# Three moves in the instruction queues of a gated-delta attention stage: a score product ahead of the output product, the last inverse step behind the output projection, a normalization behind a convolution

## The chip, the cores and the metric

The kernel runs on one core of a Trainium2 chip. The metric is device time in microseconds (us), from one launch of the whole program. The core has five engines that work from queues of their own, each in its written order: TensorE (PE in the profile, its weight loads are PEld), VectorE (DVE), ScalarE (ACT), GpSimd (POOL) and SyncE (SP), which issues the transfers. They wait for each other by semaphores.

## The reference

Input is `x` of 8 sequences, 256 tokens, 256 features, float32. Two layers follow, each a chain of residual sublayers: a latent attention, a second attention and a feed-forward part. The change touches only the second attention of the first layer. It is a gated delta rule with 16 heads of key and value size 128:

```python
def step(S, inp):
    qt, kt, vt, at, bt = inp
    err = jnp.einsum('bhvk,bhk->bhv', S, kt) - vt
    S = at[..., None, None] * S - bt[..., None, None] * err[..., None] * kt[:, :, None, :]
    o = jnp.einsum('bhvk,bhk->bhv', S, qt)
    return (S, o)
```

q, k and v are projections that went through a causal convolution of 4 taps over the tokens and a SiLU. The output `o` of each head is normalized over its 128 values (mean and variance), multiplied by a sigmoid gate, projected to 256 features and added to `x`.

## The kernel before

The sublayer (`delta_sublayer`) cuts the work into 64 units. A unit u is one group of 4 heads (`GH`) and one chunk of 128 tokens: 8 sequences x 4 groups x 2 chunks. Even units are the first chunk of a group, odd units the second. The recurrence inside a chunk becomes a triangular 128x128 inverse per head, which is made by repeated squaring in `step_pe(u, 0)` to `step_pe(u, 5)`. Each step is a few dozen 64x64 matmuls, and ACT copies each result back (`step_act`) before the next step can start. `corner_pe`, `corner_act`, `join_pe` and `join_act` then make the missing 64x64 block. With that the inverse of unit u is complete, and both `step_pe(u + 1, 0)` and `y_pe(u)` wait for `join_act(u)`.

Between the steps PE runs other work, by an order that is written out by hand in one loop for each engine. In the loop's round u, e = u - 1 is the unit whose outputs are being finished:

- `y_pe(e)` multiplies the inverse by the values, and `y_act` copies it out. `kk_pe(u + 1)` makes the key by key scores of the next unit, from which `nT_dve(u + 1)` and, much later in the round, `n_pe(u + 1)` follow.
- `project_pe` runs four times in a round (rounds q to q + 3 of the projections for the next group). `evacuate_act` copies each out, in most rounds with three instructions of which the last writes `raw` and signals. `taps_dve(G, r)` waits for that signal and adds the three other taps with six instructions on DVE, and `sigmoid_act` and `silu` follow.
- `o_pe(e)` makes the output of 4 heads. `o_stats_dve(e)` takes its mean and variance, POOL makes the reciprocal root (`o_rstd_pool`, L1532, tile `d_o_rs`), `o_normal_dve(e)` (L1539, tile `d_o_n`) applies both, `oT_pe(e)` (L1547) transposes it, `oT_act(e)` (L1553) applies weight and bias, `og_pool(e)` (L1561) multiplies by the gate, and `out_pe(e)` (L1571) projects. All of it lies in one round.
- POOL's queue also holds `kq_pool` (tiles `d_kg` and `d_qg`, even rounds), behind `o_rstd_pool` and ahead of `og_pool`.

PE's order at the end of a round is: step 5, `oT_pe(e)`, `qk_pe(u)`, `corner_pe(u)`, `project_pe(q + 3)`, `join_pe(u)`, `out_pe(e)`. Lines of the profile that matter here: L1133 projection, L1154 copy to `raw`, L1164 taps, L1230 key scores, L1341 the constants with which step 0 and later steps begin, L1372 step 5, L1394 its copy to `d_tT`, L1405 corner, L1423 join, L1431 the join's copy, L1444 `y_pe`, L1453 `y_act`.

Of the kernel before, what the change touches and what calls it, by code (L numbers as in the profile page):

```python
# [187 lines left out]
def transpose_tokens_pe(core, bank, src, ready, it):  # L188

    out = bank[:, :].rearrange("p (c t) -> p c t", c=KC)  # L190
    for t in range(NT):
        for c in range(KC):
            last = core.nc.tensor.transpose(out[:, c, t * P:(t + 1) * P], src[:, t, c * P:(c + 1) * P],  # L193
                                            core.ident[:])
    return last
# [729 lines left out]
UNITS = NB * CHUNKS  # L925
# [55 lines left out]
def need(eng, sem, count):  # L981

    if count > 0:
        eng.wait_ge(sem, count)


def delta_sublayer(core, w):

    nc, ins = core.nc, core.ins
    with ExitStack() as ctx:  # L990
# [62 lines left out]
        def xnT_pe(pe, b, rounds):  # L1053

            pe.wait_ge(*core.ln_out(b - 1, NT))
            need(pe, g.proj_out, rounds)
            transpose_tokens_pe(core, b_proj, core.xn, core.ln_out, b - 1)\
                .then_inc(core.xnT_in_psum.sem, 1)
# [137 lines left out]
        def where(u):  # L1196

            G, c = u // 2, u % 2
            return G, (G % GROUPS) * GH, c, G % 2, slice(c * P, (c + 1) * P)
# [24 lines left out]
        def kk_pe(pe, u):  # L1224
            G, h0, c, buf, tok = where(u)
            pe.wait_ge(g.qkv_ready, G * CONV + 2)
            need(pe, g.n_ready, u)
            need(pe, g.k_ready, u // 2)
            for j in range(GH):
                last = nc.tensor.matmul(b_kk[:, j * P:(j + 1) * P], kT[:, buf, j, tok],  # L1230
                                        kT[:, buf, j, tok], start=True, stop=True)
            last.then_inc(g.kk_in_psum, 1)
# [184 lines left out]
        def join_pe(pe, u):  # L1417

            pe.wait_ge(g.step_out, STEPS * u + LEVELS + 1)
            for j in range(GH):  # L1420
                pair, c = j // 2, j % 2
                cols = half(pair)
                last = nc.tensor.matmul(b_step[half(0), c, cols], corner[half(c), 0, cols],  # L1423
                                        corner[half(c), 1, cols], start=True, stop=True,
                                        tile_position=(c * HALF, 0), skip_group_check=True)
            last.then_inc(g.step_in_psum, 1)
# [108 lines left out]
        def o_normal_dve(dve, e):  # L1535
            dve.wait_ge(g.o_rstd, e + 1)
            need(dve, g.oT_in_psum, e)
            for j in range(GH):
                last = nc.vector.tensor_scalar(o_n[:, j], b_o[:, j * P:(j + 1) * P],  # L1539
                                               o_mv[:, j, 0:1], o_rs[:, j:j + 1], ALU.subtract,  # L1540
                                               ALU.mult)
            last.then_inc(g.o_normal, 1)
# [43 lines left out]
        with nc.Block() as block:  # L1586
# [9 lines left out]
            @block.tensor  # L1596
            def _(pe):
                xnT_pe(pe, 0, 0)
                ab_pe(pe, 0)
                for q in range(RPG):  # L1600
                    project_pe(pe, q)
                kk_pe(pe, 0)
                n_pe(pe, 0)
                for u in range(UNITS + 1):
                    e, n, q = u - 1, u % CHUNKS, rounds_of(u)
                    live = u < UNITS
                    if live:
                        step_pe(pe, u, 0)
                    if e >= 0:
                        y_pe(pe, e)  # L1610
                    if u + 1 < UNITS:
                        kk_pe(pe, u + 1)
                    if n == CHUNKS - 2 and u + 2 < UNITS:
                        ab_pe(pe, u // CHUNKS + 1)
                    if live:
                        step_pe(pe, u, 1)
                    if q is not None:
                        project_pe(pe, q)
                    if live:
                        step_pe(pe, u, 2)  # L1620
                    if e >= 0:
                        o_pe(pe, e)
                        if e % 2 == 0:
                            state_pe(pe, e)
                    if live:
                        step_pe(pe, u, 3)
                    if q is not None:
                        project_pe(pe, q + 1)
                    if u + 1 < UNITS:
                        n_pe(pe, u + 1)  # L1630
                    if live:
                        v_pe(pe, u)
                        step_pe(pe, u, 4)
                    if q is not None:
                        project_pe(pe, q + 2)
                    if live and u % 2 == 0:
                        k_pe(pe, u)
                    if e >= 0 and e % 2 == 0:
                        ks_pe(pe, e)
                    if live:  # L1640
                        step_pe(pe, u, 5)
                    if e >= 0:
                        oT_pe(pe, e)
                    if live:
                        qk_pe(pe, u)
                        corner_pe(pe, u)
                    if q is not None:
                        project_pe(pe, q + 3)
                    if live:
                        join_pe(pe, u)  # L1650
                    if e >= 0:
                        out_pe(pe, e)
                    if n == CHUNKS - 3 and u + 3 < UNITS:
                        xnT_pe(pe, u // CHUNKS + 1, q + 4)

            @block.vector
            def _(dve):
                ln_stats_dve(core, dve, -1, 0)
                ln_normalize_dve(core, dve, -1, 0)
                ab_dve(dve, 0)  # L1660
                for r in range(CONV):
                    taps_dve(dve, 0, r)
                    if r < 2:
                        silu(dve, 0, r)
                decay_dve(dve, 0)
                last_dve(dve, 0)
                nT_dve(dve, 0)
                for u in range(UNITS + 1):
                    e, n, G = u - 1, u % CHUNKS, u // 2
                    ahead = G + 1 if G + 1 < ALL_GROUPS and u < UNITS else None  # L1670
                    if u + 1 < UNITS:
                        decay_dve(dve, u + 1)
                        if u % 2 == 1:
                            last_dve(dve, u + 1)
                    if u % 2 == 1 and ahead is not None:
                        taps_dve(dve, ahead, 3)
                    if e >= 0 and e % 2 == 0:
                        yw_dve(dve, e)
                    if n == 1 and u > 1:
                        residual_dve(dve, u // CHUNKS - 1)  # L1680
                    if u + 1 < UNITS:
                        nT_dve(dve, u + 1)
                    if u % 2 == 0 and ahead is not None:
                        taps_dve(dve, ahead, 0)
                    if n == CHUNKS - 2 and u + 2 < UNITS:
                        ab_dve(dve, u // CHUNKS + 1)
                    if e >= 0:
                        o_stats_dve(dve, e)
                    if e >= 0 and u % 2 == 0:
                        o_normal_dve(dve, e)  # L1690
                    if ahead is not None:
                        taps_dve(dve, ahead, 1 if u % 2 == 0 else 4)
                    if e >= 0 and u % 2 == 1:
                        o_normal_dve(dve, e)
                    if u % 2 == 0 and ahead is not None:
                        silu(dve, ahead, 0)
                    if e >= 0 and e % 2 == 0:
                        rhs_dve(dve, e)
                    if ahead is not None:
                        taps_dve(dve, ahead, 2 if u % 2 == 0 else 5)  # L1700
                    if u < UNITS:
                        pT_dve(dve, u)
                    if u % 2 == 0 and ahead is not None:
                        silu(dve, ahead, 1)
                    if n == 3 and u + 5 < UNITS:
                        ln_stats_dve(core, dve, u // CHUNKS, u // CHUNKS + 1)
                    if n == 4 and u + 4 < UNITS:
                        ln_normalize_dve(core, dve, u // CHUNKS, u // CHUNKS + 1)
                residual_dve(dve, NB - 1)
# [933 lines left out]
```

## Time and profile before

| what | value |
|---|---|
| time, median of 3 runs | 3857.29 us (3853.21 to 3858.45) |
| the profiled execution | 3853.21 us, with a span of 3851.4 us |
| PE busy in the span | 3481.0 us, 90% |
| PE weight loads busy | 2811.1 us, 73% |
| DVE busy | 2369.1 us, 62% |
| ACT busy | 1895.2 us, 49% |
| POOL busy | 778.6 us, 20% |
| the delta sublayer's loop | from about 649 us to about 2098 us of the span |

Busy times are of one execution, taken by the hardware profiler. The ends of matmuls are modelled, so a busy PE isn't PE at its peak. Idle time of an engine counts only where another engine's end hangs on it. PEclk is the clock that TensorE was granted, as a share of 2.4 GHz: 0.50 is 1.2 GHz.

### The profile page before, as it was taken

How to read it: one execution, taken by the hardware profiler on the slowest of the kernel's cores; microseconds unless marked ns; L12 is line 12 of the kernel's file. 1: busy time of each engine (PE TensorE's matmuls, PEld its weight loads, DVE VectorE, ACT ScalarE, POOL GpSimd, SP SyncE). 2: the span in 40 equal slices, each digit the busy share in tenths (PEclk: the TensorE clock that was granted, in tenths of full speed). 3: DMA queues.
4: the chain of work that ended last, by engine and by line, in shares of the span. 5: the costliest groups of instructions: out<-in, count | busy, mean ns of one | idle time of the engine just before them, and what ended most of it. 6: DMA issues, size and time to landing. Idle time of an engine off the chain costs nothing. (4 is left out here: it accounts for less than half of the span.)

```text
span 3851.4 us, 89209 instructions
## 1 busy us (share of the span) xinstructions
PE 3481.0 (90%) x35196; PEld 2811.1 (73%) x35196; DVE 2369.1 (62%) x6031; ACT 1895.2 (49%) x4673; POOL 778.6 (20%) x797
## 2 busy tenths in 40 slices
PE   4999987999999999999997779998899977769998
PEld 3777755888888888888886457776688855547887
DVE  2666644777777787878775246665555545545554
ACT  1555523666666666666664045554444323434442
POOL 1322211223222222222222022322100011110000
PEclk8999977999999999999998589999999988889999
DMA  2000020000000000000000220000000000000000
GB/s 90 1 1 1 1 114 20 16 22 16 22 16 22 20 22 22 19 19 19 19 19 10 67 81 1 1 1 1 1 1 1 1 1 1 1 1 1 1 1 23
DMA packets 56949, 67.24 MB, mean 17 GB/s; under 512 B 11092, under 2 KB 46166, under 8 KB 54998
## 3 DMA queue, kind: packets, MB, share of 16 engines
q1 hardware_dynamic: 56534, 61.53, 5.1%
q8 instruction: 282, 4.62, 0.5%
q14 instruction: 133, 1.09, 0.1%
HBM read 59.22 MB, written 2.29 MB: 16 GB/s over the span
## 5 line engine op out<-in xcount | busy, mean ns | idle before, releaser
L1164 DVE SCALAR_TENSOR_TENSOR d_acc<-d_raw,d_taps,d_acc 128x255 f32<-128x255 f32 (+2 forms) x1152 | 642.8, 599 | 147.1 <-ACT d_raw L1154 133.4
L1389 ACT COPY d_power<-bank 128x768 f32<-128x768 f32 x320 | 259.1, 810 | 218.7 <-PE bank L1382 218.7
L2170 ACT ACTIVATE m_probs<-bank,m_nmax 128x128 f32<-128x128 f32 (+1 forms) x512 | 166.2, 436 | 264.9 <-DVE m_nmax L2162 264.9
L1152 ACT ACTIVATE d_acc<-bank,d_tap_bias,d_taps 128x256 f32<-128x256 f32 x384 | 196.0, 561 | 167.0 <-PE bank L1133 159.3
L536 POOL TENSOR_TENSOR a_q<-a_rope 64x512 f32<-64x512 f32 x128 | 163.3, 1276 | 320.4 <-DVE a_rope L526 276.6
L526 DVE TENSOR_TENSOR a_rope<-bank,a_sinT 32x512 f32<-32x512 f32 x256 | 177.4, 693 | 5.6
L576 ACT ACTIVATE a_probs<-bank,a_nmax 128x128 f32<-128x128 f32 x256 | 93.6, 366 | 168.3 <-DVE a_nmax L567 168.3
L513 PE MATMUL bank<-a_latT,a_wq 128*128 128x256 f32 x512 | 169.3, 413 | 5.4 <-DVE a_rope L526 4.5
L603 ACT COPY a_probsT<-bank 128x512 f32<-128x512 f32 (+1 forms) x260 | 137.3, 580 | 55.6 <-PE bank L594 54.6
L1192 POOL TENSOR_TENSOR d_qT<-d_acc,d_sigm 128x512 f32<-128x512 f32 x64 | 84.4, 1319 | 369.5 <-ACT d_sigm L1174 369.5
L184 POOL TENSOR_TENSOR rstd<-var_eps,minus_half 128x2 f32<-128x2 f32 x66 | 47.1, 714 | 552.8 <-DVE var_eps L166 531.3
L2162 DVE TENSOR_REDUCE m_nmax<-bank 128x4 f32<-128x512 f32 (+1 forms) x128 | 116.6, 952 | 64.2 <-PE bank L2152 64.2
L514 PE MATMUL bank<-a_qT,a_wq 128*128 128x256 f32 x512 | 156.0, 387 | 0.0
L554 PE MATMUL bank<-a_latT,a_q 128*128 128x256 f32 x512 | 154.4, 384 | 0.0
L1532 POOL TENSOR_TENSOR d_o_rs<-d_o_var,minus_half 128x4 f32<-128x4 f32 x64 | 69.5, 1086 | 402.4 <-DVE d_o_var L1526 402.4
L2170 ACT ACTIVATE b_probs<-bank,b_nmax 128x128 f32<-128x128 f32 (+1 forms) x256 | 83.1, 436 | 135.0 <-DVE b_nmax L2162 135.0
L2194 DVE COPY m_probsT<-bank 128x384 f32<-128x384 f32 x128 | 71.2, 556 | 125.2 <-PE bank L2179 123.8
L520 DVE TENSOR_TENSOR a_rope<-bank,a_cosT 64x512 f32<-64x512 f32 x128 | 88.9, 695 | 88.6 <-PE bank L514 88.2
L1382 PE MATMUL bank<-d_power 64*64 64x64 f32 x4096 | 142.6, 218 | 0.0
L2283 PE MATMUL bank<-m_xT,m_w_up 128*128 128x256 f32 x512 | 138.1, 392 | 2.5 <-DVE m_hidden L2309 2.4
L1363 PE MATMUL bank<-d_power 64*64 64x128 f32 x3072 | 139.9, 271 | 0.0
L1133 PE MATMUL bank<-xnT,d_wq 128*128 128x256 f32 x512 | 129.1, 396 | 6.4 <-ACT d_raw L1154 4.4
(293 smaller groups left out, 9369.8 us busy)
## 6 DMA issues: line engine op xcount, KB each, us to landing
d_alpha<-d_alpha_rows SPq DMA_DIRECT2D x64, 256.0 KB, 3.4
d_g_decay<-d_running_rows SPq DMA_DIRECT2D x32, 258.0 KB, 3.5
a_w_o<-in_a_w_o SPq DMA_DIRECT2D x2, 2048.0 KB
a_q_nope<-in_a_q_nope SPq DMA_DIRECT2D x2, 1536.0 KB
x<-in_x SPq DMA_DIRECT2D x8, 256.0 KB, 4.1
d_wk<-in_d_wk SPq DMA_DIRECT2D x1, 2048.0 KB
d_wq<-in_d_wq SPq DMA_DIRECT2D x1, 2048.0 KB
d_wv<-in_d_wv SPq DMA_DIRECT2D x1, 2048.0 KB
```

The lines of the kernel that those rows point to most:

```text
L513: nc.tensor.matmul(out, wq0[:, h], latT[:, it % 2, 0], start=True, stop=False)
L514: last = nc.tensor.matmul(out, wq1[:, h], qT1[:, it % 2], start=False, stop=True)
L526: last = nc.vector.tensor_tensor(rope2[other], b_q[rows, :].rearrange("p (j t) -> p j t", j=2), sinT[rows].rearrange("p (j t) -> p j t", j ...
L536: nc.gpsimd.tensor_tensor(q[CL:P, n % 2], rope1[CL:P], rope2[CL:P], ALU.add)\
L554: nc.tensor.matmul(out[:, P:3 * P], q[:, n % 2, j, P:T], keys, start=False, stop=False, skip_group_check=True)
L1152: nc.scalar.activation(acc[:, r % 3, j], b_proj[:, j * T:(j + 1) * T], ACT.Identity, scale=taps[:, r // 2, h, 3:4], bias=tap_bias[:, r // ...
L1164: last = nc.vector.scalar_tensor_tensor(out=acc[:, r % 3, j, d:T], in0=raw[:, r % 2, j, 0:T - d], scalar=taps[:, r // 2, h, 3 - d:4 - d], ...
L1363: nc.tensor.matmul(lhsT=uT, rhs=power[half(r), s, lo_v:lo_v + P], start=False, stop=True, **tile(s, r, lo_v, P))
L1382: last = nc.tensor.matmul(lhsT=v, rhs=uT, start=False, stop=True, **tile(s, r, lo_u, HALF))
L1389: nc.scalar.copy(power[:], b_step[:, :, 0:3 * P]).then_inc(g.step_out, 1)
L2170: last = nc.scalar.activation(probs[:, s % 2, i, cols], heads[:, i, cols], ACT.Exp, bias=nmax[:, s % 2, t, i:i + 1])
L2283: nc.tensor.matmul(out[:, n * T:(n + 1) * T], w[:, c, lo:lo + P], xT[:, b % DEPTH, c], start=(c == 0 and n == 0), stop=(w is w_up and c == ...
```

## The change

Three calls move inside the round; nothing is added or taken out. On PE, `kk_pe(u + 1)` now comes ahead of `y_pe(e)`, and `join_pe(u)` comes behind `out_pe(e)` (and, once in 8 rounds, behind `xnT_pe`, the transposes of the next sequence). On DVE, `o_normal_dve(e)` of even rounds now comes behind `taps_dve(ahead, 1)`, as it does already in odd rounds behind `taps_dve(ahead, 4)`.

```diff
@@ tensor queue
                     if live:
                         step_pe(pe, u, 0)
+                    if u + 1 < UNITS:
+                        kk_pe(pe, u + 1)
                     if e >= 0:
                         y_pe(pe, e)
-                    if u + 1 < UNITS:
-                        kk_pe(pe, u + 1)
@@ tensor queue, end of the round
                     if q is not None:
                         project_pe(pe, q + 3)
-                    if live:
-                        join_pe(pe, u)
                     if e >= 0:
                         out_pe(pe, e)
                     if n == CHUNKS - 3 and u + 3 < UNITS:
                         xnT_pe(pe, u // CHUNKS + 1, q + 4)
+                    if live:
+                        join_pe(pe, u)
@@ vector queue
                     if e >= 0:
                         o_stats_dve(dve, e)
-                    if e >= 0 and u % 2 == 0:
-                        o_normal_dve(dve, e)
                     if ahead is not None:
                         taps_dve(dve, ahead, 1 if u % 2 == 0 else 4)
-                    if e >= 0 and u % 2 == 1:
+                    if e >= 0:
                         o_normal_dve(dve, e)
```

## Rows read from the trace of the kernel before

**Rows 1.** Busy time by engine in 670 to 2060 us: PE, PEld, DVE, ACT, POOL, then PEclk

```profile
670.00:2060.00 1390.00, 1372.36 (x21153) 1167.93 (x21153) 1088.74 (x3015) 888.97 (x1673) 392.80 (x313) 1.00 0.07 19
```

**Rows 2.** PE's waits in 670 to 2060 us: us in total, times, longest

```profile
PE bank L1405 <- ACT d_tT L1394: 11.7, 30, 0.4
PE bank L1341 <- ACT d_tT L1431: 1.6, 1, 1.6
PE bank L1341 <- ACT d_power L1389: 0.9, 1, 0.9
```

**Rows 3.** DVE's waits in 670 to 2060 us

```profile
DVE d_acc L1164 <- ACT d_raw L1154: 114.2, 30, 5.9
...
DVE d_nT L1241 <- PE bank L1230: 47.5, 31, 2.1
DVE d_o_n L1539 <- POOL d_o_rs L1532: 33.6, 30, 1.1
```

**Rows 4.** Timeline of DVE in even round 34: start, length, instruction, [idle before]

```profile
1431.36 0.17 DVE L1526 TENSOR_SCALAR d_o_var<-d_o_mv 128x4 f32<-128x4 f32 x1
1432.65 1.36 DVE L1539 TENSOR_SCALAR d_o_n<-bank,d_o_mv,d_o_rs 128x128 f32<-128x128 f32 x4 [1.12 <-POOL d_o_rs L1532]
1433.93 3.47 DVE L1164 SCALAR_TENSOR_TENSOR d_acc<-d_raw,d_taps,d_acc 128x255 f32<-128x255 f32 x6
```

**Rows 5.** Line L1164 alone in 1433.9 to 1437.3 us: shortest, median, longest in ns

```profile
L1164 DVE SCALAR_TENSOR_TENSOR d_acc<-d_raw,d_taps,d_acc x6: 473/479/1253, 1433.9 to 1436.9; 128x255 f32<-128x255 f32 x2, 128x254 f32<-128x254 f32 x2, 128x253 f32<-128x253 f32 x2
```

**Rows 6.** Timeline of POOL in the same round

```profile
1432.58 1.18 POOL L1319 TENSOR_TENSOR d_kg<-d_kT,d_g_decay 128x512 f32<-128x512 f32 x1
1433.72 1.19 POOL L1321 TENSOR_TENSOR d_qg<-d_qT,d_g_decay 128x512 f32<-128x512 f32 x1
1438.55 1.38 POOL L1561 TENSOR_TENSOR d_og<-d_oT,d_gT 128x512 f32<-128x512 f32 x1 [3.64 <-ACT d_oT L1553]
```

**Rows 7.** Timeline of ACT in the same round

```profile
1432.39 0.58 ACT L1154 COPY d_raw<-bank 128x512 f32<-128x512 f32 x1
...
1436.92 0.75 ACT L1394 COPY d_tT<-bank 64x256 f32<-64x256 f32 x2
1437.70 0.78 ACT L1553 ACTIVATE d_oT<-bank,d_o_b,d_o_w 128x512 f32<-128x512 f32 x1
```

**Rows 8.** Timeline of PE in the same round

```profile
1435.79 0.66 PE L1547 MATMUL bank<-ident,d_o_n 128*128 128x128 f32 x4
...
1437.72 0.27 PE L1405 MATMUL bank<-ident,d_tT 64*64 64x64 f32 x1 [0.39 <-ACT d_tT L1394]
```

**Rows 9.** Timeline of the weight loads at the end of odd round 33

```profile
1415.79 1.59 PEld L1133 LDWEIGHTS bank<-xnT,d_wg 128*128 128x128 f32 x8
1417.72 0.31 PEld L1423 LDWEIGHTS bank<-d_corner 64*64 64x64 f32 x8 [0.33 <-issue]
1418.10 1.59 PEld L1571 LDWEIGHTS bank<-d_wo,d_og 128*128 128x128 f32 x8
1420.02 0.20 PEld L1341 LDWEIGHTS bank<-d_signs,ident_bf 64*64 64x64 bf16 x12 [0.33 <-issue]
```

**Rows 10.** Timeline of two joins whose copy nothing delays, rounds 0 and 62

```profile
670.50 0.37 ACT L1431 COPY d_tT<-bank 64x256 f32<-64x256 f32 x1
671.01 0.36 PE L1341 MATMUL bank<-d_signs,ident_bf 64*64 64x128 bf16 x12 [1.55 <-ACT d_tT L1431]
...
2068.56 0.45 PE L1423 MATMUL bank<-d_corner 64*64 64x64 f32 x8 [0.49 <-ACT d_corner L1415]
2069.05 0.36 ACT L1431 COPY d_tT<-bank 64x256 f32<-64x256 f32 x1 [0.55 <-PE bank L1423]
```

**Rows 11.** Timeline at the start of round 34: `y_pe` and its copy

```profile
1421.01 1.16 PE L1444 MATMUL bank<-d_yw,d_tT 128*128 128x128 f32 x8
1422.21 0.58 ACT L1453 COPY d_y<-bank 128x512 f32<-128x512 f32 x1 [0.25 <-PE bank L1444]
```

**Rows 12.** PE's waits of one kind in 3140 to 3400 us, a later sublayer

```profile
PE bank L2143 <- ACT b_probsT L2187: 36.4, 14, 2.6
```

**Rows 13.** Busy time in the 4.0 us behind those waits, three of 14

```profile
3149.10:3153.10 4.00, 3.98 (x44) 2.87 (x45) 2.38 (x4) 0.52 (x3) 0.00 (x0) 1.00 0.00 0
...
3200.10:3204.10 4.00, 4.00 (x37) 1.97 (x37) 1.34 (x2) 0.00 (x0) 0.00 (x0) 0.50 0.02 4
...
3396.40:3400.40 4.00, 2.96 (x36) 1.40 (x36) 2.38 (x4) 0.52 (x3) 0.00 (x0) 0.66 0.00 0
```

## The prediction

> **What bounds the kernel now.** I read the page first and then only the stage that the change touches. In its steady part, 670 to 2060 us, PE is busy for 1372.36 of 1390.00 us, at a granted clock of 1.00, while DVE has 1088.74 us of work, ACT 888.97 and POOL 392.80 [rows 1]. So PE sets the pace there. The second view was the list of PE's waits in the same stretch [rows 2]. The reader is to see how short it is: 30 waits of 0.39 us for the copy of step 5 and two single ones, 14.2 us together, none of them for DVE or POOL. I read it as follows: PE never waits for DVE now, so making DVE's results earlier can't pay, while anything that makes a result later than PE reaches it is paid for in full. DVE does wait, 30 times 1.12 us for POOL's root and 30 times 3.8 us for `raw` [rows 3]. The third view was the timeline, of an even round (34) and of the end of an odd one (33), for the slack of each result that is moved. The rounds repeat each other to a few hundredths of a us, so one stands for all of its kind. Round 34 begins at 1420.02 us [rows 9], the next at 1442.34 by the same timeline.
>
> **Edit 1: `kk_pe` ahead of `y_pe`.** The same matmuls in the other order. `kk_pe` waits for nothing that isn't long done. `y_pe` comes some 1.0 us later, so its copy ends near 1423.8 instead of 1422.79 [rows 11]; its first user on PE is `o_pe`, which stands behind step 1, a projection and step 2, at about 1426.6 in that round. The copy delays the ACT queue by a few tenths ahead of the copy of step 1, and a projection of 1.59 us of weight loads (the length in [rows 9]) covers that. `nT_dve` gets its input about 1 us earlier, which shortens DVE's 47.5 us of waits there, but in even rounds DVE's next work then waits for `raw` anyway [rows 3]. Cost 0. If the cover were gone, it would be at most the few tenths on ACT; a gain is excluded, since PE waits for none of these [rows 2].
>
> **Edit 2: `join_pe` behind `out_pe`.** Before, the order is projection, join, output projection, next step 0. The join's copy runs on ACT under the output projection and costs PE nothing. From the projection's first load to the first load of step 0 it is 1420.02 - 1415.79 = 4.23 us, two gaps of 0.33 us included, each ahead of 64x64 work that follows 128x128 work [rows 9]. After, step 0 stands directly behind the join and needs its copy. I put the chain together: loads of projection and output projection 1.59 + 1.59, one gap 0.33, then the join's matmuls 0.45, then 0.04 until its copy starts (2068.56 + 0.45 = 2069.01, the copy at 2069.05), the copy 0.36, and 0.14 from the copy's end to step 0 (670.87 to 671.01) [rows 10]. That is 4.50 us, and 4.57 if the seam between join and output projection of 0.07 (1418.03 to 1418.10) stays. The edit costs 0.27 to 0.34 us a round. I take 0.30, for 62 rounds: 19 us. One of the two gaps goes away, since the join and step 0 are both 64x64 work, but the exposed copy costs more than the gap gave. What would hide the copy is work that stands between join and step 0, and there is none left. The join would also wait with the output projection for `og`, if that were late. In round 34 `og` ends at 1439.93 [rows 6], and an output projection without the join ahead of it could start at about 1439.7: 0.2 us, if this edit stood alone. With edit 3 both move (below).
>
> **Edit 3: `o_normal_dve` behind `taps_dve(ahead, 1)` in even rounds.** This is the large one. Before, DVE waits 1.12 us for POOL's root and normalizes from 1432.65 to 1434.01, and `oT_pe` uses it at 1435.79 [rows 4, 8]. The slack is 1.78 us. Now the normalization stands behind six tap instructions, and behind their wait: the taps need `raw`, which ends at 1432.97 [rows 7]. So they start at 1433.00 and not at 1431.5.
> How long do they take? In the old place they took 3.47 us, of which five instructions had about 0.48 us and one 1.253 us [rows 5]. The long one began at 1433.93 and ended behind POOL's `qg`, which ran to 1434.91 [rows 6]. I read this as one tap instruction that stood until POOL's was through. Starting at 1433.00 the taps meet two POOL instructions, `kg` until 1433.76 and `qg` behind it. The first tap ends near 1434.2, the second near 1435.4, and four more, at the spacing of (3.47 - 1.25) / 5 = 0.44 us, end at 1437.15: 4.15 us. The normalization, 1.36 us with an overlap of 0.08, ends at 1438.43, and the transposes start at about 1438.49 instead of 1435.79. That is a stall of 2.70 us on PE.
> The Trainium skill, page "SBUF — State Buffer", section "Who interferes with whom", says that a DVE instruction with two inputs in SBUF contends with a GpSimd instruction that reads SBUF, and that the later one fully blocks. By that rule each of the two POOL instructions holds up one tap, as in the 4.15 us. By the old length of 3.47 us, moved as it is, the stall would be 2.0 us and the edit's cost some 20 us smaller.
> Not all of the stall reaches the end of the round. `corner_pe` waits 0.39 us today for a copy that ends at 1437.67 and doesn't move [rows 2, 7, 8]; that wait is swallowed. The rest, 2.31 us, is pure delay: behind it PE's queue holds `qk_pe`, the corner, the projection, the output projection and the join. The edit acts in even rounds 2 to 60, 30 of them (in 62 there are no taps left): 30 x 2.31 = 69 us. From below: with taps of 3.47 us, 30 x 1.62 = 49 us. The 1.12 us of waiting that DVE saves buys nothing, since PE waits for DVE nowhere else. What is late next: `oT_act` and `og_pool` move with the transposes. ACT 0.78 and POOL 1.38 us [rows 6, 7] behind 1439.2 give `og` at 1441.4, and the output projection, with the corner now near 1440.0 and 2 us of projection between, comes at 1442.0. So there is no second stall. DVE's end of the round moves by about 1 us while PE's moves by 2.6, so odd rounds stay free of waits for DVE.
>
> **The clock.** A new idle of 2.7 us comes once in two rounds, and the stage ran at 1.00 so far. The trace has a near case: in 3140 to 3400 us PE waits 14 times for 2.6 us [rows 12]. In the 4.0 us behind each, the granted clock is 1.00 in 7 cases and 0.50 to 0.72 in the other 7, that is partly or wholly at 1.2 GHz [rows 13]. The time lost there is (1 - clock) x 4.0, summed over the 14 it is 10 us, 0.7 us a stall. Over 30 stalls: 21 us. From both sides: 0, if the clock holds, and 30 x 2.0 = 60 us, if every stall is followed by 4 us at 0.50.
>
> **Sum.** 0 + 19 + 69 + 21 = 109 us, against the profiled execution's own 3853.21 us: 3962 us. That execution is 4 us under the median of the runs; I leave this out of the sum, as it is 0.1%.
>
> **Rivals.**
> - The clock holds at 1.00. The stage's idles so far were at most 1.6 us [rows 2], so nothing speaks for or against at 2.7. 3853 + 88 = 3941 us.
> - The clock falls behind every stall: 3853 + 88 + 60 = 4001 us.
> - The late normalization is hidden: this needs `oT_pe` to come 2.7 us later by itself. The slack of 1.78 us [rows 4, 8] is measured, and the move takes 4.4 us (1434.01 to 1438.43), so it would have to be less than half of that. Then only edit 2 is left: 3872 us.
> - Faster. DVE's waits for POOL (33.6 us, [rows 3]) go away, and `nT` comes earlier. If the end of DVE's queue in each pair of rounds set the pace, the kernel would gain those 33.6 us: 3820 us. It decides once PE waits for DVE more than 0.5 us a round; rows 2 show no such wait at all, and PE busy at 99% speaks against it.
>
> **Chances.** Forecast, with a partly falling clock, 0.45; the clock holds 0.27; it falls behind every stall 0.13; hidden normalization 0.07; faster 0.04; within 0.2% 0.04, by edits that cancel in a way I don't see. About 0.2% (8 us) is what a measurement of this kernel can tell from no change. Faster 0.04, same 0.04, slower 0.92. The range goes from 3853 + 19 + 49 = 3921, the low bound with a steady clock, to 3853 + 88 + 60 = 4001.
>
> **What would show it.** In the list of PE's waits of the stage, L1547 <- DVE `d_o_n` with 30 waits of about 2.7 us, and L1341 <- ACT L1431 with some 60 waits of about 0.5 us. The wait L1405 <- L1394 is gone in even rounds. Taps 1 start right behind `raw` and take about 4.1 us. DVE's wait for `d_o_rs` is gone. The even rounds grow from 22.3 to about 24.9 us, the odd ones to 22.6. The stage's granted clock is below 1.00. I am wrong if `oT_pe` doesn't wait, if the taps don't lengthen, or if the clock stays at 1.00.

## The result

The changed kernel takes 3963.69 us (median of 4 runs, 3958.11 to 3967.0), the kernel before 3857.87 us (4 runs). The ratio is 1.0274, with a 95% interval of 1.0256 to 1.0292: 106 us slower. The forecast was 3962 us in a range of 3921 to 4001. The profiled execution of the changed kernel took 3967.43 us, with a span of 3965.7 us.

Nearly all of it lies in the delta stage, the only part in which anything was moved. The line of step 0 (L1366) shows it in its first and last start: before and after, in this order.

```profile
L1366 PE MATMUL bank<-d_nT,d_n x1024: 217/218/219, 649.0 to 2071.5; 64*64 64x64 f32 x171
```

```profile
L1366 PE MATMUL bank<-d_nT,d_n x1024: 217/218/312, 650.6 to 2180.9; 64*64 64x64 f32 x171
```

From 1422.5 us the stage grew to 1530.3 us, by 107.8. The spans of the two profiled executions (3851.4 and 3965.7 us) differ by 114.3 us; the other 6.5 lie ahead of the stage and behind it. Part of that is chance: the kernel before's profiled execution was 4.7 us under its median. PE's waits in the changed kernel, 670 to 2160 us, stand against [rows 2]:

```profile
PE bank L1547 <- DVE d_o_n L1539: 83.0, 30, 3.1
PE bank L1341 <- ACT d_tT L1431: 35.0, 61, 1.6
```

Before, the whole list came to 14.2 us. Now the transposes wait 30 times for the normalization on DVE, 2.77 us on average: 3.1 us in the seven rounds that also hold `ab_pe` (once in eight, another small projection), 2.7 in the others. Step 0 waits 61 times for the join's copy: once 1.6 us, as before, and 60 times 0.56. The 30 waits of the corner are gone from the list. The granted clock, before 1.00 [rows 1], is 0.99:

```profile
670.00:2160.00 1490.00, 1367.82 (x21001) 1176.81 (x21000) 1119.43 (x3007) 890.92 (x1669) 394.59 (x312) 0.99 0.07 18
```

Round 34 of the changed kernel, first DVE, then POOL, then PE, in the form of [rows 4, 6, 8]:

```profile
1491.23 0.17 DVE L1526 TENSOR_SCALAR d_o_var<-d_o_mv 128x4 f32<-128x4 f32 x1
1492.88 4.18 DVE L1164 SCALAR_TENSOR_TENSOR d_acc<-d_raw,d_taps,d_acc 128x255 f32<-128x255 f32 x6 [1.48 <-ACT d_raw L1154]
1496.98 1.36 DVE L1539 TENSOR_SCALAR d_o_n<-bank,d_o_mv,d_o_rs 128x128 f32<-128x128 f32 x4
```

```profile
1492.46 1.17 POOL L1319 TENSOR_TENSOR d_kg<-d_kT,d_g_decay 128x512 f32<-128x512 f32 x1
1493.59 1.37 POOL L1321 TENSOR_TENSOR d_qg<-d_qT,d_g_decay 128x512 f32<-128x512 f32 x1
```

```profile
1495.26 0.46 PE L1372 MATMUL bank<-d_power 64*64 64x64 f32 x16
1498.40 0.66 PE L1547 MATMUL bank<-ident,d_o_n 128*128 128x128 f32 x4 [2.67 <-DVE d_o_n L1539]
1498.89 1.06 PE L1297 MATMUL bank<-d_qT,d_kT 128*128 128x128 f32 x8
```

The reader is to see three things. The taps begin only when `raw` is there (a wait of 1.48 us), not when the statistics are ready. They take 4.18 us where they took 3.47 in their old place [rows 4], and two POOL instructions lie beside them; a run below shows that these are the cause. And PE stands idle for 2.67 us in the middle of its round until the normalization ends at 1498.34.

The seam between odd round 33 and round 34, weight loads, against [rows 9], and the two rows that set its end:

```profile
1475.23 1.59 PEld L1133 LDWEIGHTS bank<-xnT,d_wg 128*128 128x128 f32 x8
1476.85 1.70 PEld L1571 LDWEIGHTS bank<-d_wo,d_og 128*128 128x128 f32 x8
1478.88 0.31 PEld L1423 LDWEIGHTS bank<-d_corner 64*64 64x64 f32 x8 [0.33 <-issue]
1479.86 0.23 PEld L1341 LDWEIGHTS bank<-d_signs,ident_bf 64*64 64x64 bf16 x12 [0.67 <-issue]
```

```profile
1479.38 0.37 ACT L1431 COPY d_tT<-bank 64x256 f32<-64x256 f32 x1 [1.52 <-PE bank L1423]
```

From the projection's first load to step 0 it is 1479.86 - 1475.23 = 4.63 us, before 4.23. By the starts of step 0 an odd round went from 22.32 to 22.75 us, an even one from 22.3 to 25.0, and one with `ab_pe` from 25.0 to 28.1. Six of the 30 even rounds with a stall are 1.5 us longer still.

### The profile page after: what moved, and what is told of

It reads as the page before. It is cut to its first block and busy times, and to the rows that moved or that the text cites. A ratio compares the mean times of both kernels' runs of the same rounds, so it can differ in the third digit from the quotient of the medians.

```text
span 3965.7 us, 89209 instructions
## 1 busy us (share of the span) xinstructions
PE 3483.0 (88%) x35196; PEld 2825.4 (71%) x35196; DVE 2404.0 (61%) x6031; ACT 1901.3 (48%) x4673; POOL 782.3 (20%) x797
## 5 line engine op out<-in xcount | busy, mean ns | idle before, releaser
L1164 DVE SCALAR_TENSOR_TENSOR d_acc<-d_raw,d_taps,d_acc 128x255 f32<-128x255 f32 (+2 forms) x1152 | 641.1, 598 | 214.3 <-ACT d_raw L1154 200.7
```

The source lines that it names most:

```text
L1164: last = nc.vector.scalar_tensor_tensor(out=acc[:, r % 3, j, d:T], in0=raw[:, r % 2, j, 0:T - d], scalar=taps[:, r // 2, h, 3 - d:4 - d], ...
```

## The experiments

All kernels were timed against the kernel before on the same chip, in 3 rounds, those with small effects in 5. Each kernel's diff is against the kernel before.

**Each edit by itself.** Edit 3 alone:

```diff
-                    if e >= 0 and u % 2 == 0:
-                        o_normal_dve(dve, e)
                     if ahead is not None:
                         taps_dve(dve, ahead, 1 if u % 2 == 0 else 4)
-                    if e >= 0 and u % 2 == 1:
+                    if e >= 0:
                         o_normal_dve(dve, e)
```

> Edit 3 alone: the normalization of even rounds behind the taps, all else as before. My theory (PE stalls at the transposes for the late normalization, 2.7 us in 30 rounds, of which a wait at the corner gives some back): 30 x 2.3 = 69 us slower, and 5 to 20 us more where the clock falls behind a stall, so 74 to 89 us slower than before. Rival (the loss comes mostly from PE's own reordering): under 40 us slower. Rival (hidden): no change.

Measured: 3989.92 us against 3858.85, ratio 1.0333 (1.0319 to 1.0347), 131 us slower. That is more than all three edits together, and more than my 74 to 89. The stalls are those of the changed kernel; the clock is not (PE's waits in 670 to 2170 us, then busy time in the 4.0 us behind the stall of round 34 and in 670 to 2160 us):

```profile
PE bank L1547 <- DVE d_o_n L1539: 83.2, 30, 3.1
```

```profile
1508.30:1512.30 4.00, 4.00 (x30) 3.57 (x31) 3.93 (x8) 1.67 (x3) 1.36 (x1) 0.50 0.03 9
670.00:2160.00 1490.00, 1401.18 (x20656) 1191.22 (x20654) 1101.50 (x2961) 876.04 (x1641) 388.35 (x307) 0.96 0.07 18
```

An even round whose stall is not followed by a fall lasts 24.6 us here, that is 22.3 and the 2.3 of the theory. There is one such round, the first. Each of the other 29 is 1.5 to 2.9 us longer (those with `ab_pe` measured against 27.7 us), since PE ran at 1.2 GHz for a while behind its stall. The same window behind the stall of round 34 in the changed kernel has a clock of 1.00, the one behind the stall of round 32 has 0.61:

```profile
1449.20:1453.20 4.00, 4.00 (x31) 3.66 (x32) 3.93 (x8) 1.67 (x3) 1.36 (x1) 0.61 0.02 5
1498.40:1502.40 4.00, 4.00 (x38) 3.58 (x39) 3.93 (x7) 1.77 (x4) 1.43 (x1) 1.00 0.03 7
```

The stage grew by 128.8 us: 30 x 2.3 = 69 us of stalls, 3 us more in the seven rounds that also hold `ab_pe` (the longest waits, 3.1 us), and the other 57 us of lost clock. This is no accident of one execution: over the whole span the granted clock was 0.930 to 0.932 in all four timed executions of this kernel, and 0.946 to 0.949 in all four of the changed one. My account of the stall holds; my account of the clock doesn't.

Edit 2 alone:

```diff
-                    if live:
-                        join_pe(pe, u)
                     if e >= 0:
                         out_pe(pe, e)
                     if n == CHUNKS - 3 and u + 3 < UNITS:
                         xnT_pe(pe, u // CHUNKS + 1, q + 4)
+                    if live:
+                        join_pe(pe, u)
```

> Edit 2 alone: the join behind the output projection. My theory (the join's copy is exposed ahead of step 0; the two traces give 4.23 us before and 4.63 us after from the projection's first load to step 0): 62 x 0.40 = 25 us slower, and in the 31 even rounds some 0.2 us more for og, so 25 to 31 us slower, with 62 waits of L1341 for ACT L1431 of about 0.55 us. Rival (the saved gap of 0.33 us pays for the copy): within 5 us of before.

Measured: 3894.73 us, ratio 1.0088 (1.0074 to 1.0102), 36 us slower by the medians, above the 25 to 31 that I expected, though the interval (29 to 39 us) reaches into them. In the profiled execution the stage is 31.5 us longer: odd rounds 22.75 us, even ones 22.9. The waits in 670 to 2060 us:

```profile
PE bank L1341 <- ACT d_tT L1431: 34.4, 60, 1.6
PE bank L1405 <- ACT d_tT L1394: 11.8, 30, 0.4
```

Edit 1 alone:

```diff
-                    if e >= 0:
-                        y_pe(pe, e)
                     if u + 1 < UNITS:
                         kk_pe(pe, u + 1)
+                    if e >= 0:
+                        y_pe(pe, e)
```

> Edit 1 alone: the key scores ahead of y. My theory (nobody on PE waits for either result; the seam behind step 0 is 0.03 us longer in the changed kernel's timeline): 0 to 2 us slower, which can't be told from no change. Rival (the earlier nT helps, or the later y hurts): over 8 us faster or slower.

Measured: 3863.18 us, ratio 1.0012 (1.0003 to 1.0021). That is 4 us (1 to 8), just above no change, and a wait that I had excluded is its trace:

```profile
PE bank L1230 <- DVE d_kT L1187: 2.2, 7, 0.3
```

In one round of eight the last SiLU of the keys on DVE ends 0.3 us after PE gets to `kk_pe`, and the round takes 22.7 instead of 22.3 us. In the changed kernel that wait isn't there: edit 3's stall makes PE later, and this SiLU ends 0.9 us before step 0 starts.

**What the stall is made of.** Edit 3, and with it, in the POOL queue, its two products put out of the taps' way (only the POOL part is shown):

```diff
-                    if u % 2 == 0 and u < UNITS:
-                        kq_pool(pool, G)
                     if u % 2 == 1 and ahead is not None:
                         silu(pool, ahead, 3)
                     if e >= 0:
                         og_pool(pool, e)
+                    if u % 2 == 0 and u < UNITS:
+                        kq_pool(pool, G)
```

> Edit 3 alone as in the run of that edit, and POOL's kg and qg products of even rounds put behind og, so that POOL is idle while the taps ahead of the normalization run. My theory (two POOL instructions lengthen those taps from 2.7 to 4.2 us, and this is part of the stall): taps 2.7 us, stall at the transposes 1.2 to 1.3 us instead of 2.7, so 30 x 0.9 = 26 us slower than before and no half clock. Rival (the taps' length doesn't depend on POOL, only the order on DVE counts): as slow as edit 3 alone.

Measured: 3885.63 us, ratio 1.0068 (1.0054 to 1.0081), 27 us slower. Taps and normalization of an even round, and the stall:

```profile
1444.85 2.71 DVE L1164 SCALAR_TENSOR_TENSOR d_acc<-d_raw,d_taps,d_acc 128x255 f32<-128x255 f32 x6 [1.48 <-ACT d_raw L1154]
1447.48 1.36 DVE L1539 TENSOR_SCALAR d_o_n<-bank,d_o_mv,d_o_rs 128x128 f32<-128x128 f32 x4
```

```profile
PE bank L1547 <- DVE d_o_n L1539: 35.9, 30, 1.2
PE bank L1471 <- DVE d_yw L1462: 2.6, 7, 0.4
```

POOL beside the taps costs 4.18 - 2.71 = 1.47 us of the stall. Without it the stall is 1.2 us, and no clock falls. Of the 131 us of edit 3, 104 go away with a move on an engine that PE doesn't even wait for: some 44 by the shorter stalls (30 x 1.47), the most of the rest by the clock. The 27 us that stay aren't all stall. An even round is 0.81 us longer, 24 us in all, and once in eight rounds DVE is now late for `yw` (second row), which makes that odd round 23.4 instead of 22.75 us.

Edit 3 by a third: the normalization behind two of the six taps of even rounds.

```diff
-                    if e >= 0 and u % 2 == 0:
-                        o_normal_dve(dve, e)
+                    if ahead is not None and u % 2 == 0:
+                        taps_dve(dve, ahead, 1, [1])
+                    if e >= 0 and u % 2 == 0:
+                        o_normal_dve(dve, e)
                     if ahead is not None:
-                        taps_dve(dve, ahead, 1 if u % 2 == 0 else 4)
+                        if u % 2 == 0:
+                            taps_dve(dve, ahead, 1, [2, 3])
+                        else:
+                            taps_dve(dve, ahead, 4)
```

> In even rounds the normalization stands behind two of the six tap instructions, not behind all six. My theory (PE's stall is the normalization's end less 1.78 us of slack, and each of two POOL instructions holds up one tap): the two taps last 2.3 to 2.4 us from 1433.0 us of the kernel before's round 34, the normalization ends at 1436.7, the transposes wait 1.0 us, and 0.4 us of it comes back at the corner: 30 x 0.6 = 17 us slower than before, with no half clock. Rival (only the order counts, a step of some kind): as slow as edit 3 alone, 131 us. Rival (hidden below some delay): no change.

Measured: 3881.51 us, ratio 1.0058 (1.0044 to 1.0071), 23 us slower. The two taps take 2.37 us, as worked out, and the transposes wait 0.95 us on average (0.86, and 1.24 with `ab_pe`):

```profile
1445.44 2.37 DVE L1164 SCALAR_TENSOR_TENSOR d_acc<-d_raw,d_taps,d_acc 128x255 f32<-128x255 f32 x2 [1.48 <-ACT d_raw L1154]
```

```profile
PE bank L1547 <- DVE d_o_n L1539: 28.4, 30, 1.2
PE bank L1471 <- DVE d_yw L1462: 1.8, 7, 0.3
```

The few us beyond my 17 come once in eight rounds (the sixth of each eight), where DVE is now late for `yw` (second row) and the round takes 23.3 instead of 22.75 us.

**What edit 2 costs.** Edit 2, with the key scores between join and step 0 in even rounds:

```diff
+                    cover = u % 2 == 0 and 0 < u and u + 1 < UNITS
+                    if cover:
+                        kk_pe(pe, u + 1)
                     if live:
                         step_pe(pe, u, 0)
...
-                    if u + 1 < UNITS:
+                    if u + 1 < UNITS and not cover:
                         kk_pe(pe, u + 1)
```

> Edit 2 alone, but at the start of even rounds the key scores stand between the join and step 0. My theory (edit 2 costs the join's copy laid bare ahead of step 0, 0.55 us a round, and some 1 us of other matmuls hides it): no wait of L1341 for ACT L1431 at those 31 seams, so 31 x 0.55 = 17 us less than edit 2 alone, which was 36 us slower than before: about 19 us slower. Rival (the cost lies in the order of join and output projection itself): as slow as edit 2 alone.

Measured: 3878.57 us, ratio 1.0045 (1.003 to 1.006), 18 us slower, half of edit 2.

```profile
PE bank L1341 <- ACT d_tT L1431: 18.3, 31, 1.6
PE bank L1405 <- ACT d_tT L1394: 11.8, 30, 0.4
```

With 31 of the 62 waits gone, the cost is halved by the medians (36 to 18 us); in the traces the stage's growth falls from 31.5 to 18.3 us. A pair of an odd and an even round takes 45.20 us, against 45.64 with edit 2 and 44.64 before. So a covered seam costs next to nothing, and the 0.56 us that are left are the even round's 0.58. Edit 2's price is the copy of the join, laid bare, and in even rounds some 0.15 us of waiting for `og` besides.

**Which edit spares the clock.** Pairs of edits, each as above.

> Edits 2 and 3 together. Edit 3 alone was 131 us slower, more than all three edits (106), and its granted clock fell behind 29 stalls, against 6 with all three. Theory A (edit 2 shifts the stalls in time, and so spares the clock): 100 to 110 us slower, clock falls behind few stalls. Theory B (edit 1 is what spares the clock): 131 + 28 = 159 us slower.

Measured for edits 2 and 3: 3962.03 us, ratio 1.0262 (1.0247 to 1.0277), 101 us slower.

> Edits 1 and 3 together. Theory A (edit 2 spares the clock): as edit 3 alone, 131 us slower, clock falls behind nearly every stall. Theory B (edit 1 spares it): 69 to 85 us slower.

Measured for edits 1 and 3: 3982.32 us, ratio 1.0318 (1.0301 to 1.0335), 121 us slower. The stage in both, the first pair first:

```profile
670.00:2160.00 1490.00, 1368.96 (x21036) 1178.23 (x21039) 1116.20 (x3005) 897.73 (x1669) 397.31 (x312) 0.99 0.07 18
```

```profile
670.00:2160.00 1490.00, 1403.11 (x20731) 1193.08 (x20732) 1103.00 (x2965) 869.99 (x1642) 387.53 (x307) 0.96 0.07 18
```

Of the three edits, then, edit 2 is the one that spares the clock. That it does so by the timing of the stalls, as theory A says, these runs don't show. Edit 2 costs 36 us by itself, and yet the pair with it is 30 us cheaper than edit 3 alone, by the clock. In both kernels PE waits 2.7 us at the same place in its round. Two things differ: the time from one stall to the next, 47.8 us with edit 2 and 46.9 without it (24.6 + 22.3) before any lost clock is added, and the idle of 0.56 us ahead of each step 0, which only edit 2 has. Where the clock fell with edit 2, it did so behind two stalls in a row: in three such pairs in the changed kernel, and in two with edits 2 and 3. No run has the one difference without the other, so why the clock falls behind 29 stalls here and behind 4 to 6 there stays open.

All three edits, with POOL's products behind `og`:

> All three edits, and POOL's kg and qg products of even rounds behind og. My theory (shorter taps leave a stall of 1.2 us, after which no clock falls): 28 us of edit 2 and 27 of the shortened stall, 50 to 60 us slower than before, granted clock 1.00 in the stage. Rival (the stage loses clock at any new wait): over 65 us slower.

Measured: 3915.7 us, ratio 1.0143 (1.0127 to 1.0158), 55 us slower. Waits and clock in 670 to 2060 us:

```profile
PE bank L1547 <- DVE d_o_n L1539: 34.6, 29, 1.2
PE bank L1341 <- ACT d_tT L1431: 32.9, 59, 0.6
```

```profile
670.00:2060.00 1390.00, 1318.62 (x20325) 1133.48 (x20324) 1081.55 (x2909) 860.02 (x1612) 392.27 (x302) 1.00 0.07 19
```

Once the stalls are short the two prices add up: 27 and 28 us.

**Better than both.** The rows of before name one wait that PE does have, at the corner [rows 2]. ACT reaches the copy of step 5 late, behind a copy of `k_tok` that nobody needs so soon.

```diff
                     if live:
-                        if not odd:
-                            k_act(act, u)
                         step_act(act, u, 5)
+                        if not odd:
+                            k_act(act, u)
```

> The kernel before, with ACT's copy of k_tok in even rounds put behind the copy of step 5. My theory (the trace's 30 waits of the corner, 0.39 us each, come from ACT reaching the copy of step 5 too late, and PE sets the pace, so that they are worth their length): 12 us faster than before. Rival (the wait comes back at the next instruction, or for k_tok): no change.

Measured: 3849.67 us, ratio 0.9981 (0.9972 to 0.999), 9 us faster. The corner's wait is gone from the list of waits, and the stage is 10.4 us shorter. Even rounds are 0.43 us shorter, which is 13 us. Some of it comes back, as the rival said: two odd rounds of each eight grow by 0.36 and 0.22 us, as PE now reaches `d_yw` before DVE has written it. In PE's weight loads, 670 to 2060 us:

```profile
PEld bank L1471 <- DVE d_yw L1462: 1.9, 7, 0.3
```

The key scores behind the first projection:

```diff
                     if e >= 0:
                         y_pe(pe, e)
-                    if u + 1 < UNITS:
-                        kk_pe(pe, u + 1)
...
                     if q is not None:
                         project_pe(pe, q)
+                    if u + 1 < UNITS:
+                        kk_pe(pe, u + 1)
```

> The kernel before, with the key scores put behind the first projection of the round, ahead of step 2. My theory (the gap ahead of 64x64 work is 0.33 us behind matmuls of 256 columns and 0.12 us behind matmuls of 128 columns, and PE sets the pace): 62 x 0.21 = 13 us faster than before. Rival (step 1 now waits for ACT's copy of step 0, since only y lies between): up to 62 x 0.3 = 19 us slower, with waits of L1341 for ACT L1389.

Measured: 3859.43 us, ratio 1.0002 (0.9993 to 1.0011), no change. Both of my theories fail. The gap ahead of step 2 is in the loads alone: the kernel before has, on the matmul side,

```profile
1423.85 1.99 PE L1133 MATMUL bank<-xnT,d_wk 128*128 128x256 f32 x8
1425.77 0.25 PE L1341 MATMUL bank<-d_signs,ident_bf 64*64 64x128 bf16 x4
```

so the projection's last matmul still runs (to 1425.84, by its modelled end) when the next step starts. This gap of 0.33 us in the loads was never idle time.

Both moves together:

> Both moves on the kernel before: ACT's copy of k_tok behind the copy of step 5, and the key scores behind the first projection. My theory: 12 + 13 = 25 us faster than before. Rival: one of them eats the other's slack, and the sum is below 15 us.

Measured: 3847.45 us, ratio 0.9969 (0.9957 to 0.998), 11 us faster than the kernel before, the lowest median of all. It is below the rival's 15 us, mostly for the reason of the run before it: the second move is worth nothing by itself. Behind the first move it is worth a little in the trace, where the two odd rounds are back at 22.75 and 22.31 us; the intervals of the two kernels overlap (0.9957 to 0.998 and 0.9972 to 0.999).

## Why the prediction was right, and where it wasn't

The total was right to 2 us, and that is better than its terms were. It forecast 109 us of change, and 106 were measured; the sum also started from an execution 4.7 us under the median. Term by term, in the changed kernel's stage (107.8 us longer):

- **What bounds the kernel: right.** PE sets the pace in the stage. A copy that reached PE earlier by 0.39 us in 30 rounds gave 9 us back, and every result that came later than PE reached it was paid for.
- **Edit 1, forecast 0: right in the changed kernel, not quite alone.** Alone it costs 0.12% (0.03 to 0.21), some 4 us. The step "`kk_pe` waits for nothing that isn't long done" was wrong there in one round of eight, where the keys' SiLU ends at that very time.
- **"The rounds repeat each other": wrong for two of each eight.** In the kernel before, the rounds with `ab_pe` take 25.0 us and the odd rounds ahead of them 22.75. In the first kind edit 3 cost 0.4 us more than elsewhere, and in the second three of the experiments met a wait for `yw`.
- **Edit 2, forecast 19 us, measured 28** (61 rounds of 0.43 to 0.44 us, and 1.1 in round 62, where no projection stands ahead of the output projection, so that the join waits with it for `og`). The mechanism is shown by the covered seams, which cost next to nothing. The term that was mis-sized is the chain: 4.50 to 4.57 us by the estimate, 4.63 measured. The output projection's loads took 1.70 us behind a projection, not 1.59. A further 0.03 us a round comes in at the start of the round. Alone it costs more, 36 us, since even rounds grow by 0.6 us: there `og` ends at about the time at which the output projection could start, for which the prediction had named 0.2 us.
- **Edit 3, forecast 69 us, measured 71.** The even round grew by 2.72 us, of which 0.44 is edit 2's, so 30 x 2.28 (the same 2.28 as with edit 3 alone), and 0.4 us more in each of the seven rounds with `ab_pe`. The taps took 4.18 us (forecast 4.15), the stall was 2.67 (2.70), and the corner's wait was swallowed. The Trainium skill, page "SBUF — State Buffer", section "Who interferes with whom", calls the port pair that the two engines share an exclusive lock, and says that the order of issue decides who blocks. The trace agrees: with POOL's two products out of the way the taps took 2.71 us.
- **The clock, forecast 21 us, measured about 9** (six rounds of 1.5 us). The step that failed is the rate: I took half of the stalls from another sublayer's waits of 2.6 us [rows 12, 13]. Here it was 6 of 30, and in the kernel with edit 3 alone 29 of 30, which cost 57 us. With that price the changed kernel would have come out near 3858 + 28 + 71 + 57 = 4014 us, outside the range.

Edit 2's term was 9 us too small, edit 3's 2 too small and the clock's 12 too large. That they cancelled is luck.

## What to carry to other kernels

Where one engine sets the pace and its list of waits is nearly empty, expect an order change on another engine to win only if it shortens a wait that is in that list; what it makes late can cost. Look up the slack of the moved result first (here 1.78 us), and count the wait of what it is moved behind as well as its work. A copy that feeds the bounding engine needs other work between its source and its user; a queue order that looks like a swap of two independent items takes that cover away. Before you count a gap between weight loads as time to win, see whether the matmul rows have it too; here they didn't.

## What the runs showed of the hardware

- A tap instruction on VectorE (two inputs in SBUF, 0.48 us) that met a POOL product ended only behind that one's end, one instruction for each of POOL's: 2.71 us for six taps beside an idle POOL, 3.47 beside one product, 4.18 beside two. It went the other way too: POOL's second product, which began while a tap was under way, took 1.37 us instead of 1.19.
- From the join's last matmul (by its modelled end) to the start of its copy on ScalarE it was 0.05 us, the copy took 0.37, and step 0 started 0.14 us behind it.
- Idles of 1.2 us in every second round left TensorE's granted clock at 1.00, those of 2.7 us didn't always: with stalls of the same length at the same place of the round, half clock followed behind 29 of 30 in one kernel and behind 6 of 30 in another, whose rounds were 0.44 us longer and held an idle of 0.56 us each. The price of the first was 57 us, on top of 72 for the stalls themselves.
